# First feed-forward matrix in f32, side taps of the convolution on VectorE from PSUM

### What is the reference?

```python
def act_quant(x):
    scale = 127.0 / jnp.clip(jnp.max(jnp.abs(x), axis=-1, keepdims=True), 1e-05)
    return jnp.clip(jnp.round(x * scale), -128, 127) / scale

def weight_quant(w):
    scale = 1.0 / jnp.clip(jnp.mean(jnp.abs(w)), 1e-05)
    return jnp.clip(jnp.round(w * scale), -1, 1) / scale

h = bit_linear(x, w1)                       # act_quant(x) @ weight_quant(w1).T, 256 -> 1024
h = depthwise_conv1d(h.transpose(0, 2, 1), conv_w, conv_b)   # three taps along the 36 tokens of an image
h = jax.nn.silu(h.transpose(0, 2, 1))
return bit_linear(h, w2)                    # 1024 -> 256
```

### What was edited?

The quantised input is multiplied by its token's scale before the transposes, in f32, so that the product leaves TensorE already rescaled. The first matrix is kept in f32, in a region shared with two tiles of the attention, and is therefore cast later, after the seventh attention step. `dequantise` is gone. The units rotate over three pairs of PSUM banks, ScalarE's middle tap and both of VectorE's side taps read PSUM, and POOL has no part in the units. The third pair of banks is the one that `mix_con` used between the units, so `mix_con` now runs after unit 15. The input transposes are f32, and the separate product that spread the scales over the rows is gone.

```diff
-DVE_TAPS = (2, 4, 6, 15)
-MIX_AFTER = (3, 5, 7, 9)
...
+        def unit_banks(n):
+            banks = [wide[:, 0:2, :], wide[:, 2:4, :], rows_pair[:, :, :]][n % 3]
+            return banks.rearrange("p q (i t) -> p (q i) t", i=GI)[:, :, 0:T]
...
-        w1q = sb("w1q", [P, DC, HID], BF16)
+        w1q = view(region_v, 0, DC, HID)
...
-                    inc(ts(xq[:, j, :], u[:, j, :], ROUND + 127.0, ROUND, ALU.min, ALU.subtract), "xq_ok")
+                    inc(ts(u[:, j, :], u[:, j, :], ROUND, q_sc[:, 3, j:j + 1], ALU.subtract, ALU.mult), "xq_ok")
...
-            def dequantise(n):
-                half = n // HC
-                dve.wait_ge(S["f1_ps"], n + 1)
...
-                inc(tt(conv_a[n % 3].rearrange("p (q t) -> p q t", q=2), wide[:, 2 * (n % 2):2 * (n % 2) + 2, 0:GT],
-                       inv_rows[:, 2 * GT * half:2 * GT * (half + 1)].rearrange("p (q t) -> p q t", q=2), ALU.mult), "f1_a")
-
             def convolve(n):
                 m = n % HC
-                a = conv_a[n % 3].rearrange("p (i t) -> p i t", t=T)
+                a = unit_banks(n)
                 y = conv_y[n % 3].rearrange("p (i t) -> p i t", t=T)
-                if n in DVE_TAPS:
-                    dve.wait_ge(S["f1_y0"], n + 1)
-                    step(stt(y[:, :, 1:T], a[:, :, 0:T - 1], cw[:, m, 0:1], y[:, :, 1:T], ALU.mult, ALU.add))
-                else:
-                    dve.wait_ge(S["f1_y1"], pool_taps_before(n) + 1)
+                dve.wait_ge(S["f1_y0"], n + 1)
+                step(stt(y[:, :, 1:T], a[:, :, 0:T - 1], cw[:, m, 0:1], y[:, :, 1:T], ALU.mult, ALU.add))
                 inc(stt(y[:, :, 0:T - 1], a[:, :, 1:T], cw[:, m, 2:3], y[:, :, 0:T - 1], ALU.mult, ALU.add), "f1_y")
...
-                if n >= 2:
-                    pe.wait_ge(S["f1_a"], n - 1)
+                if n == 2:
+                    pe.wait_ge(S["bf_w"], 4)
+                if n >= 3:
+                    pe.wait_ge(S["f1_y"], n - 2)
                 for q in range(2):
                     g = 2 * half + q
                     for k in range(DC):
-                        ins = mm(wide[:, 2 * (n % 2) + q, 0:GT], w1q[:, k, m * P:m * P + P], xTb[:, k, g * GT:(g + 1) * GT],
+                        ins = mm(unit_banks(n)[:, q * GI:(q + 1) * GI], w1q[:, k, m * P:m * P + P], xT[:, k, g * GT:(g + 1) * GT],
                                  start=k == 0, stop=k == DC - 1)
...
-                if n in MIX_AFTER:
-                    mix_con(MIX_AFTER.index(n))
...
+            for i in range(4):
+                mix_con(i)
             magnitude_turn(1)
...
-                        if g == 0 and a == 0:
-                            ternary(0)
...
+                if n == FIRST + 2:
+                    act.wait_ge(S["o_ps"], FIRST + 1)
+                    ternary(0)
...
-                act.wait_ge(S["f1_a"], n + 1)
+                act.wait_ge(S["f1_ps"], n + 1)
...
-                ins = act.activation(conv_y[n % 3], conv_a[n % 3], ACT.Identity, bias=conv_b[:, m:m + 1], scale=cw[:, m, 1:2])
-                if n in DVE_TAPS:
-                    inc(ins, "f1_y0")
-                    return
-                if pool_taps_before(n) >= 2:
-                    act.wait_ge(S["f1_y1"], pool_taps_before(n) - 1)
-                inc(act.activation(conv_t[pool_taps_before(n) % 2], conv_a[n % 3], ACT.Copy, scale=cw[:, m, 0:1]), "f1_y0")
+                inc(act.activation(conv_y[n % 3].rearrange("p (i t) -> p i t", t=T), unit_banks(n), ACT.Identity,
+                                   bias=conv_b[:, m:m + 1], scale=cw[:, m, 1:2]), "f1_y0")
...
-            for n in range(2 * HC):
-                if n in DVE_TAPS:
-                    continue
-                y = conv_y[n % 3].rearrange("p (i t) -> p i t", t=T)[:, :, 1:T]
-                pool.wait_ge(S["f1_y0"], n + 1)
-                inc(pool.tensor_tensor(y, y, conv_t[pool_taps_before(n) % 2].rearrange("p (i t) -> p i t", t=T)[:, :, 0:T - 1], ALU.add), "f1_y1")
```

More of the change, by code:

```diff
@@ L80, in rounded @@
     return sems["q2_ok"], sum(i not in ACT_TILES for i in range(j + 1))
-def pool_taps_before(n):
-    return sum(k not in DVE_TAPS for k in range(n))
 def pair_blocks(stage):
@@ L110, in vit_tower @@
         xT = sb("xT", [P, DC, NTOK])
-        xTb = xT[:, 0, :].bitcast(BF16).rearrange("p (c t) -> p c t", c=DC)
         def projection_bank(j):
@@ L136, in vit_tower @@
         region_w = sb("region_w", [P, HC * P + NTOK])
+        region_v = sb("region_v", [P, 2112])
         def view(region, start, *shape):
@@ L155, in vit_tower @@
         h2 = view(region_h, 0, HC, NTOK)
-        xq = region_h[:, (HC - 1) * NTOK:HC * NTOK].bitcast(BF16).rearrange("p (j d) -> p j d", j=NT)
         qk_raw = [view(region_r, 0, DC, GT), view(region_r, 576, DC, GT)]
@@ L169, in vit_tower @@
         oT = xT
-        conv_a = [view(region_r, 576 * i, 2 * GT) for i in range(3)]
         conv_y = [view(region_r, 1728 + 576 * i, 2 * GT) for i in range(3)]
-        conv_t = [view(region_r, 3456 + 576 * i, 2 * GT) for i in range(2)]
         ssm_t = [view(region_r, i * 2 * GT, 2, GT) for i in range(6)]
@@ L207, in vit_tower @@
         vbd = [sb(f"vbd{i}", [P, DC, 4, 8 * (DK + 1)]) for i in range(2)]
-        vbd4 = sb("vbd4", [P, DC, 4, 8 * (DK + 1)])
-        vm4 = sb("vm4", [P, DC, 4, P])
+        vm4 = view(region_v, 0, DC, 4, P)
+        vbd4 = view(region_v, 1024, DC, 4, 8 * (DK + 1))
         sm4 = sb("sm4", [P, H, 32])
         inv_rows = sb("inv_rows", [P, NTOK])
-        identb = sb("identb", [P, P], BF16)
         powers = sb("powers", [P, 2, T])
@@ L270, in vit_tower @@
             q4_ok vbd_ones
-            wo_ps wo_h xq_ok xq_ps xq_t f1_ps f1_a f1_y0 f1_y1 f1_y f1_h2 mx_ok mx_ps mx_sc ms_ps ms_sb q_mul
+            wo_ps wo_h xq_ok xq_ps xq_t f1_ps f1_y0 f1_y f1_h2 mx_ok mx_ps mx_sc ms_ps ms_sb q_mul
             q2_ok q2_sum q2_act f2_ps f2_h du_ok fb_ps fwd_g scan_ok bwd_a bwd_b spec_ok cf_ps cf_h
@@ L274, in vit_tower @@
             w_sum w_tot w_clip w_ok cw_ok ssm_ps ssm_sb lam_ps lam_sb pow_ok bf_t bf_ps bf_z ld_mix bf_bias bf_zz xm_up xm_down mx_up bf_w cm_ps cm_ok ld_cb
-            dbf_u dbf_ps dbf_w ones_ok mask_ok idb_ok du_in""".split()
+            dbf_u dbf_ps dbf_w ones_ok mask_ok du_in""".split()
         names += [f"ld_x{j}" for j in range(NT)]
@@ L529, in add_projection @@
                 stats(j)
-            dequantise(0)
-            dequantise(1)
             for n in range(2 * HC):
-                if n + 2 < 2 * HC:
-                    dequantise(n + 2)
                 convolve(n)
@@ L663, in _ @@
             sp.wait_ge(S["ssm_ps"], 8)
-            sp.wait_ge(S["w_ok"], 2)
+            sp.wait_ge(S["w_ok"], 1)
             sp.dma_start(up_e[:, :, 0:D + 1], d["w_exp"].rearrange("p (b n) -> p b n", b=HC)).then_inc(S["ld_up"], 16)
@@ L928, in mix_con @@
                     pe.wait_ge(S["xm_down"], 1)
-                    pe.wait_ge(S["bf_w"], 4)
+                    pe.wait_ge(S["f1_y"], 2 * HC - 1)
                 if i >= 2:
@@ L935, in mix_con @@
                 inc(ins, "cm_ps")
-            pe.wait_ge(S["idb_ok"], 1)
             pe.wait_ge(S["ot_sb"], STEPS)
@@ L945, in input_turn @@
                         pe.wait_ge(S["xq_t"], j - 1)
-                    tb = turn[j % 2][:, 0:P].bitcast(BF16)
                     for c in range(DC):
-                        pe.transpose(tb[:, c * P:c * P + P], xq[:, j, c * P:c * P + P], identb[:, :])
-                    inc(mm(turn[j % 2][:, 256:256 + P], q_sc[:, 3, j:j + 1].broadcast_to([P, P]), ident, start=True, stop=True), "xq_ps")
+                        ins = pe.transpose(turn[j % 2][:, c * P:c * P + P], u[:, j, c * P:c * P + P], ident)
+                    inc(ins, "xq_ps")
             def expand(n):
@@ L1254, in _ @@
             normalise(1, 1)
+            act.wait_ge(S["w_ok"], 2)
             for i in range(4):
@@ L1289, in input_evacuate @@
                     act.wait_ge(S["xq_ps"], j + 1)
[L1290 to L1293, removed]
+                    act.wait_ge(S["wo_ps"], j + 1)
+                    inc(act.activation(xT[:, :, j * P:j * P + P], turn[j % 2][:, 0:D].rearrange("p (c t) -> p c t", c=DC), ACT.Copy), "xq_t")
             def scale_evacuate(batch):
@@ L1317, in _ @@
                 silu(n)
-                if n - 1 in MIX_AFTER:
-                    mix_evacuate(MIX_AFTER.index(n - 1))
                 if n == HC + 6:
                     scale_evacuate(0)
+            for i in range(4):
+                mix_evacuate(i)
             scale_evacuate(1)
@@ L1375, in _ @@
             pool.wait_ge(S["ld_consts"], 16)
-            inc(pool.tensor_copy(identb[:, :], ident), "idb_ok")
             def indicators(buf, ind):
```

### Where does the old version spend its time?

The page is one execution under the profiler, slowest core; times in us unless marked ns, Lnnn a source line. Parts: engine busy times, 40 slices in busy tenths (PEclk is TensorE's granted clock), DMA queues, the critical chain, the costliest instruction groups (busy, mean ns, idle before and its releaser), DMA issues.

```text
span 327.8 us, 5306 instructions
## 1 busy us (share of the span) xinstructions
PE 245.1 (75%) x2035; PEld 182.6 (56%) x2035; DVE 212.7 (65%) x394; ACT 140.9 (43%) x271; POOL 110.1 (34%) x152
## 2 busy tenths in 40 slices
PE   4999899608778979674441626675567999999996
PEld 3788777406566768552220414454353556778885
DVE  0287669857976938979689889979689760001111
ACT  1022597704555763696785620045305255350000
POOL 1041236270300003331353335387969674000000
PEclk9999999966997999978575555589977899999999
DMA  6986006100460000000000900000400000001001
GB/s 210 417 336 200 0 1 190 52 17 2 78 181 6 5 2 0 2 1 0 0 0 0 127 4 0 0 0 0 127 2 0 0 1 3 0 0 34 32 32 48
DMA packets 10341, 17.30 MB, mean 53 GB/s; under 512 B 1869, under 2 KB 7501, under 8 KB 9805
## 3 DMA queue, kind: packets, MB, share of 16 engines
q1 hardware_dynamic: 10316, 16.97, 17.6%
HBM read 13.69 MB, written 1.18 MB: 45 GB/s over the span
## 4 chain that ended last, share of the span: by engine, by line
PE 43%; DVE 28%; DMA 8%; ACT 7%; issue 7%; POOL 5%; SPq 2%; ACTq 0%; DVEq 0%
PE rows L1114 9%; PE wide L1092 8%; DMA region_e<-in_up 5%; DVE region_r L493 4%; DVE inv_rows L500 3%; PE turn L726 3%; DMA region_x<-in_x 3%; DVE region_r L481 3%; PE rows L1034 3%; PE rows L726 2%; PE rows L815 2%; DVE region_r L567 2%; PE wide L803 1%; DVE region_r L564 1%; DVE stat L298 1%
## 5 line engine op out<-in xcount | busy, mean ns | idle before, releaser
L1124 ACT ACTIVATE u<-h,shift,rstd 128x256 f32<-128x256 f32 x36 | 19.3, 593 | 46.1 <-POOL shift L1400 46.1
L629 DVE TENSOR_TENSOR u<-rows,h 128x256 f32<-128x256 f32 x9 | 3.8, 425 | 53.7 <-PE rows L1114 53.7
L1092 PE MATMUL wide<-xT,w_up 128*128 128x320 f32 (+1 forms) x96 | 35.8, 520 | 0.6 <-ACT xT L1131 0.6
L1114 PE MATMUL rows<-region_e,region_h 128*128 128x256 f32 x144 | 31.2, 379 | 0.0
L1114 PEld LDWEIGHTS rows<-region_e,region_h 128*128 128x128 f32 x144 | 27.4, 190 | 3.8
L1456 POOL TENSOR_TENSOR region_r<-region_r 128x560 f32<-128x560 f32 x12 | 17.0, 1420 | 31.6 <-ACT region_r L1280 31.5
L1394 POOL TENSOR_SCALAR rs<-mv 128x2 f32<-128x2 f32 (+2 forms) x15 | 5.4, 362 | 63.3 <-DVE mv L299 63.0
L1092 PEld LDWEIGHTS wide<-xT,w_up 128*128 128x128 f32 x96 | 18.9, 202 | 12.5 <-issue 7.8
L1356 ACT ACTIVATE region_h<-wide,up_bias 128x512 f32<-128x512 f32 (+1 forms) x16 | 11.8, 739 | 19.6 <-PE wide L1092 19.5
L962 PE MATMUL wide<-xT,w1q 128*128 128x288 bf16 x64 | 14.6, 383 | 7.2 <-DVE region_r L481 6.5
L726 PE MATMUL rows<-region_w,region_x 128*128 128x256 f32 x60 | 16.3, 435 | 4.9 <-DMA region_w<-in_w_tok 4.9
(11 more groups left out here) (194 smaller groups left out, 586.2 us busy)
## 6 DMA issues: line engine op xcount, KB each, us to landing
region_x<-in_x SPq DMA_DIRECT2D x9, 384.0 KB, 11.2
out<-u SPq DMA_DIRECT2D x9, 128.0 KB, 1.7
region_e<-in_w_exp SPq DMA_DIRECT2D x1, 1028.0 KB
w_up<-in_w SPq DMA_DIRECT2D x1, 1024.0 KB, 9.0
region_e<-in_w SPq DMA_DIRECT2D x1, 1024.0 KB, 11.2
region_e<-in_ssm SPq DMA_DIRECT2D x1, 1024.0 KB
region_r<-region_e SPq DMA_DIRECT2D x8, 128.0 KB
region_e<-in_w_con SPq DMA_DIRECT2D x1, 1024.0 KB, 5.0
```

The costliest lines, as they stand in the source:

```text
L1092: ins = mm(bank, w_up[:, k, m * P:m * P + P], xT[:, k, t0 + q * size:t0 + (q + 1) * size], start=k == 0, stop=k == DC - 1)
L1114: ins = mm(rows[j % 2][:, 0:D], h2[:, m, j * P:j * P + P], con_w[:, m, :], start=m == 0, stop=m == HC - 1)
L1124: inc(act.activation(u[:, j, :], h[:, j, :], ACT.Identity, bias=shift[:, j:j + 1], scale=rstd[:, j:j + 1]), "lnq_x" if s == 1 else "ln_x")
```

### What were the times without the change?

| | before |
|---|---|
| median of 3 runs | 330.71 us (329.57 to 332.76) |
| profiled execution, its own time | 330.07 us |
| its span | 327.8 us |
| TensorE busy | 245.1 us (75%) |
| VectorE busy | 212.7 us (65%) |
| ScalarE busy | 140.9 us (43%) |
| POOL busy | 110.1 us (34%) |

### What was predicted before the run?

The prediction took TensorE's f32 pace to bound the convolution stage's first half and VectorE's work the second. It summed 330.7 - 6.0 (stage) + 1.8 (moved cast) = 326.5 us, range 321 to 333.

### Faster or slower?

Change in run time: -1.3%.

| | before | after |
|---|---|---|
| median | 330.69 us (329.57 to 332.76, 4 runs) | 326.29 us (325.86 to 328.38, 4 runs) |
| ratio | | 0.987, 95% interval 0.9825 to 0.9915 |
| span of the profiled execution | 327.8 us | 324.2 us |
| TensorE busy | 245.1 us | 259.4 us |
| VectorE busy | 212.7 us | 207.1 us |

The kernel is 1.3% faster. First the chain of waits of the kernel after, its rows that answer to those of before: start us, length us, what.

A forecast was written before the change was run, and what follows sets the result against it.

The forecast's parts named there:

- VectorE does 5.8 us less in the units, 25.6 against 31.4 us: Convolution units: dropping rescaling and POOL's addition leaves 32 VectorE taps at 0.8 us, 25.6 us, 5.8 us less.
- The stage falls from 51.5 to about 45.5 us, TensorE setting the first half, VectorE the second: First expansion to reduction after unit 15: about 45 us plus 0.5 us of gaps, 6 us less than 51.5.
- 8 x 2.07: First half of the stage: eight units at TensorE's f32 pace, 2.07 us each.
- 4 x 0.45, 2: First half: four tiles of transposes at about 0.45 us, and about 2 us for low clock and filling the pipeline.
- 8 x 1.65: Second half of the stage: eight units at VectorE's pace, 1.65 us each.
- 3 x 2.76: Second half of the stage: three VectorE reductions of 2.76 us.
- 2 and 0.5 us: 2 us of token scales on VectorE in the second half, and 0.5 us of gaps in the stage.
- The cast of the first matrix, moved onto ScalarE's chain in the attention, costs 1.8 us: Attention steps: the cast, unwaited-for in the projections, lands on ScalarE's chain; its twin took 1.90 us, charged 1.8 us.
- The mixing of the last matrix, moved behind the units, hides behind the reduction: Behind the unit loop: the moved mixing should hide behind the reduction; no time charged.
- Low clock in the whole stage, near 350 us: Rival: TensorE stays at 1.2 GHz, units cost 4.15 us, stage about 70, total near 350 us; held unlikely, no chance given.
- The partial loss in the second half: Second half of the stage: partial loss of TensorE's clock, likelier than the full loss, costing about 3 us; no chance given.

### Why was the prediction right?

The forecast was 326.5 us, 1.3% faster, and 326.29 us were measured. The mechanism was named: VectorE's work in the convolution units sets the end of the stage, and the change takes the rescaling pass from it. **That is the main cause of the gain.** With a pass of the rescaling's shape put back into the changed kernel it took 332.99 us instead of 326.29, more than the whole gain of 4.4 us. The gain needs the third pair of PSUM banks as well (below). That the total came within 0.2 us is luck: several terms were off, and they cancel. (A unit is one block of 128 hidden channels for half of the tokens; there are 16.)

- *VectorE does 5.8 us less in the units, 25.6 against 31.4 us.* Right: the 32 passes out of PSUM took 25.6 us in the trace. Taking the addition off POOL is a cost within that sum: alone in the kernel before it made the time 2.7 us longer. In the whole stage VectorE was busy for 43.8 us before and 37.1 after, and the stage became 6.1 us shorter.
- *The stage falls from 51.5 to about 45.5 us, TensorE setting the first half, VectorE the second.* Right as a whole: 45.4 us, TensorE busy for 16.6 of 16.9 us up to 163.7 us and VectorE for 20.5 of 22.5 us behind it. But the terms of the forecast, 8 x 2.07, 4 x 0.45, 2, 8 x 1.65, 3 x 2.76, 2 and 0.5 us, add up to 44.3 us; rounding up at each step made 45.5 of them. The parts missed too, by amounts that cancel. Eight expansions with their transposes took 19.0 us (140.80 to 159.82), not 20.5: a unit cost 1.94 us in the chain, two tiles of transposes together 0.44, and the two opening units 6.00 us at a granted clock of 0.69. From there to the reduction after the last unit 26.4 us passed, not 24, though a unit took 1.54 us in the chain and not 1.65, and the token scales 1.2 and not 2. The forecast left out how the pace is handed over: TensorE set it for ten expansions, and VectorE's first reduction began only at 165.17 us, after waiting 0.87 us for a silu. With half of TensorE's work in the units left out the stage fell to 41.7 us, all of it ahead of the first reduction, so that half costs 3.7 us.
- *The cast of the first matrix, moved onto ScalarE's chain in the attention, costs 1.8 us.* Right in size: the step that holds it grew from 3.64 to 5.37 us, 1.73 us more. The cast moved alone in the kernel before cost 2.7 us (1.2 to 4.1). In the profiled pair the time ahead of the stage grew by only 0.6 us: an earlier attention step took 0.9 us less after, at a granted clock of 1.00 against 0.79.
- *The mixing of the last matrix, moved behind the units, hides behind the reduction.* Right, but the term is incomplete: its old place had a cost, which the forecast left at nothing. In the kernel before VectorE stood idle for 2.76 us up to 162.47 us, for an expansion behind a mixing product of 2.08 us, and for 0.88 us at a second such place. With the mixing moved alone the idle time ahead of the rescaling fell from 5.6 to 2.4 us, but the right taps took 1.6 us more beside POOL's additions. It made the kernel before 2.0 us faster (0.8 to 3.3).
- *Low clock in the whole stage, near 350 us.* Did not come: TensorE was busy for 16.6 of 16.9 us in the first half, at a granted clock of 1.00. The partial loss in the second half that the forecast called likelier did come, 0.86 in the last 12 us, but VectorE had no gap in its work for it, so the 3 us set against it were not paid.
- *What the forecast left out.* The third pair of PSUM banks is a condition of the gain: with two pairs the changed kernel took 336.38 us, slower than before, and the stage lasted 54.2 us instead of 45.4. I had counted three pairs as given and put no price on them. And behind the stage 1.3 us were given back: one frequency product of eight instructions took 4.21 us in the chain after and 2.22 before, at the lower clock. In the two other runs that had 4.21 us there (the pass put back, the cast moved) 137.9 us passed behind the stage; in the five with 2.2 us it was 135.9 to 137.3. What decides which of the two a run gets was not tried.

These prices do not add up exactly, since each was measured with the rest of the kernel either old or new, and the intervals are one to two microseconds wide on either side: -6.7 for the pass, +2.7 for the tap, -2.0 for the mixing, +2.7 for the cast and +3.7 for the f32 product give +0.4 us and not -4.4. The 4.8 us between them may lie in what no run took alone: the third pair beside the old order of the work, ScalarE's copies that fell away, input tiles turned without the product that spread their scales. How they divide stays open. The 3.7 us too are a stage of one trace and the price of half of the f32 product, not of f32 against bf16, which no run took alone.

### What carries over to other kernels?

When a chain TensorE, ScalarE, VectorE goes round through PSUM, read its loop time against the number of buffers as well as each engine's own time: here 4.87 us over two pairs of banks made the stage 8.8 us longer, more than the pass that was saved. A slower matmul is cheap where TensorE waits anyway: with half of the f32 product left out, the part of the stage that VectorE sets stayed at 21.0 us. Work of TensorE for a later stage, placed between the units of a bound one, is not free (2.0 us here). A gap in the chain of waits is not idle time of the engine at its end: look at that engine's own timeline, 2.76 us here where the chain has 4.3. Price a moved instruction by the step that holds it, 3.64 against 5.37 us here, not by the length of a whole stage in two traces.

### What was not expected of the hardware?

- The granted clock in the stage was higher where TensorE had more work: 0.54 from 165.5 to 191.1 us before, where TensorE was busy for 9.95 of 25.6 us, and 1.00, then 0.86 after, where it was busy for 17.0 of 22.5 us. So the clock returned a part of what the dearer product costs, 1.95 to 2.2 us a unit in place of 0.55 to 0.97. With half of the f32 product left out it was 0.50 from 163 to 176 us, and the half expansion of a unit took 2.26 us there, no less than the 2.18 us of a whole one at full clock.
- A VectorE pass with both inputs in SBUF took 1.98 us beside a POOL addition and 0.79 us without. Moving other work changed the mean of these passes: 1019 ns before, 1117 ns with only the mixing moved, 802 ns with nothing on POOL.
